# One layout and one set of sixteen moves for the turned probabilities, and new orders on three engines

## The edit

The turned and the moved probabilities of both groups lie in one tensor each (the high rows at tile columns 0 to 7, the low rows at 8 to 11), and sixteen moves per unit carry both, after the unit's last turn. VectorE makes the last turns one after another. ScalarE rounds the moved probabilities after exponentials 6 and 4 of the next slot, except for the high rows of an even slot's unit, which it rounds at that slot's end. GpSimd takes the weights of q and k after the high rows and the low rows behind them; the scaling of `wo_raw` by `ga_row` goes to VectorE. The prologue, the calls of the loops and the tail, adapted in the same way, are cut.

```diff
...
@@ -116,7 +116,10 @@
         k_lo = sb("k_lo", [P, S], F32R, attn)
         with ExitStack() as early:
             x_sb = sb("x_sb", [P, NG, TPG, D], F32, early)
-        turned = [sb(f"turned{g}", [P, 4, 4 * (g + 1), 4, Q4], F32, attn) for g in range(NG)]
+
+        KT = 3 * TPG
+        turned_all = sb("turned", [P, 4, KT, 4, Q4], F32, attn)
+        turned = [turned_all[:, :, QT:KT], turned_all[:, :, 0:QT]]
         probs = sb("probs", [P, 2 * S], F32, attn)
         with ExitStack() as early:
             wmod_a = sb("wmod_a", [P, 2, DC, D], F32, early)
@@ -135,10 +138,9 @@
             x_b1 = sb("x_b1", [P, NG, TPG, D], F32, early)
             h1_hi = sb("h1_hi", [P, DC, S], F32R, early)
             h1_lo = sb("h1_lo", [P, DC, S], F32R, early)
-        pT_hi, pT_lo = [None, None], [None, None]
-        for g in range(NG):
-            pT_hi[g] = sb(f"pT_hi{g}", [P, 4, 4 * (g + 1), 4, Q4], F32R, attn)
-            pT_lo[g] = sb(f"pT_lo{g}", [P, 4, 4 * (g + 1), 4, Q4], F32R, attn)
+        pT_hi_all = sb("pT_hi", [P, 4, KT, 4, Q4], F32R, attn)
+        pT_lo_all = sb("pT_lo", [P, 4, KT, 4, Q4], F32R, attn)
+        pT_hi, pT_lo = ([pT[:, :, QT:KT], pT[:, :, 0:QT]] for pT in (pT_hi_all, pT_lo_all))
         ga_row = sb("ga_row", [P, D], F32, attn)
         attn.close()
 
@@ -365,15 +367,15 @@
                              w_attn[bass.ds(head, 2), :, 2 * D:3 * D].rearrange("k p n -> p k n")) \
                   .then_inc(wv_loaded, 16)
 
-            def move_probs(U, g):
-
-
-                sp.wait_ge(turn_done, QT * U + (QT if g == 0 else TPG))
+            def move_probs(U):
+
+
+                sp.wait_ge(turn_done, QT * U + QT)
                 for row in range(4):
                     for col in range(4):
-                        sp.dma_start(pT_lo[g][Q4 * col:Q4 * (col + 1), row].bitcast(F32).rearrange("p j t i -> p (j t i)"),
-                                     turned[g][Q4 * row:Q4 * (row + 1), col].rearrange("p j t i -> p (j t i)")) \
-                          .then_inc(p_moved[g], 16)
+                        sp.dma_start(pT_lo_all[Q4 * col:Q4 * (col + 1), row].bitcast(F32).rearrange("p j t i -> p (j t i)"),
+                                     turned_all[Q4 * row:Q4 * (row + 1), col].rearrange("p j t i -> p (j t i)")) \
+                          .then_inc(p_moved, 16)
 
             def slot(U, head=None, wo_head=None, pair=None):
 
@@ -381,8 +383,7 @@
                     load_qk(U + 2, head)
                 if wo_head is not None:
                     load_wo(U, wo_head)
-                move_probs(U, 1)
-                move_probs(U, 0)
+                move_probs(U)
                 if pair is not None:
                     load_wv(*pair)
 
@@ -541,14 +541,11 @@
                 nc.gpsimd.tensor_tensor(flat(wv_lo), flat(wv_raw), flat(wv_hi).bitcast(F32), ALU.subtract) \
                   .then_inc(wv_split, 1)
 
-            def split_wo(u, b, out_before):
-
-                pool.wait_ge(wo_loaded, 16 * (u + 1))
-                pool.wait_ge(ga_loaded, 16 * (b + 1))
-                nc.gpsimd.tensor_tensor(wo_raw[:, :], wo_raw[:, :], ga_row[:, :], ALU.mult).then_inc(wo_scaled, 1)
+            def split_wo(u, out_before):
+
+                pool.wait_ge(wo_scaled, u + 1)
                 if out_before is not None:
                     pool.wait_ge(bank_filled, out_before)
-                pool.wait_ge(wo_scaled, u + 1)
                 round_to(wo_hi[:, None, :], wo_raw[:, None, :]).then_inc(wo_rounded, 1)
                 pool.wait_ge(wo_rounded, u + 1)
                 nc.gpsimd.tensor_tensor(wo_lo[:, :], wo_raw[:, :], wo_hi[:, :].bitcast(F32),
@@ -560,39 +557,40 @@
                     nc.gpsimd.tensor_tensor(p_part(pT_lo, g, part), p_part(pT_lo, g, part).bitcast(F32),
                                             p_part(pT_hi, g, part).bitcast(F32), ALU.subtract).then_inc(p_lo_done, 1)
 
-            def slot(U, par, b=0, b_wo=None, pair=None):
-                split_qk(U + 1, first_of(U - 1, 1 - par) + PROJ[Q0] + 1)
-                split_wo(U - 1, b if b_wo is None else b_wo, first_of(U, par) + OUT_LOW + 4)
+            def slot(U, par, pair=None, has_qk=True):
+                split_probs(U - 1, 0)
+                split_wo(U - 1, first_of(U, par) + OUT_LOW + 4)
                 if pair is not None:
                     split_wv(pair)
                 split_probs(U, 1)
-                split_probs(U, 0)
+                if has_qk:
+                    split_qk(U + 2, first_of(U, par) + PROJ[Q0] + 1)
 
             split_qk(0, None)
             pool.wait_ge(lnT_done, DC * NG)
-            for g in range(NG):
-                nc.gpsimd.memset(turned[g][:, :, :, :, :], 0.0).then_inc(turned_zeroed, 1)
+            nc.gpsimd.memset(turned_all[:, :, :, :, :], 0.0).then_inc(turned_zeroed, 1)
             split_qk(1, FIRST_Q0 + 1)
             split_wv(0)
             split_probs(0, 1)
+            split_qk(2, SECOND_Q0 + 1)
             split_probs(0, 0)
-            split_qk(2, SECOND_Q0 + 1)
-            split_wo(0, 0, None)
+            split_wo(0, None)
...
@@ -703,7 +701,7 @@
                                   bias=nmax[:, i:i + 1], accum_out=rsum[:, par, i:i + 1]).then_inc(exp_done, 1)
 
             def p_round(U, g):
-                act.wait_ge(p_moved[g], MOVES * U + MOVES)
+                act.wait_ge(p_moved, MOVES * U + MOVES)
                 for part in P_PARTS[g]:
                     nc_act.activation(p_part(pT_hi, g, part), p_part(pT_lo, g, part).bitcast(F32), ACT.Copy) \
                           .then_inc(p_hi_done, 1)
@@ -722,8 +720,11 @@
 
                 softmax_exp(U, par, 7)
                 softmax_exp(U, par, 6)
+                if par == 0:
+                    p_round(U - 1, 1)
                 softmax_exp(U, par, 5)
                 softmax_exp(U, par, 4)
+                p_round(U - 1, 0)
                 z_round(at + PV_HIGH, 1, bank_of(par, PV_HIGH))
                 softmax_exp(U, par, 3)
                 softmax_exp(U, par, 2)
@@ -735,10 +736,9 @@
                 proj(K0)
                 proj(K1)
                 proj(Q1)
-                p_round(U, 1)
                 proj(Q0)
-                p_round(U, 0)
                 if par == 0:
+                    p_round(U, 1)
                     for k in range(4):
                         v_round(at + V_PAIR + k, k, bank_of(par, V_PAIR + k))
 
@@ -971,9 +970,9 @@
                 g = i // TPG
                 dve.wait_ge(exp_done, QT * U + QT - i)
                 if first:
-                    dve.wait_ge(turned_zeroed, NG)
-                elif i % TPG == TPG - 1:
-                    dve.wait_ge(p_moved[g], MOVES * U)
+                    dve.wait_ge(turned_zeroed, 1)
+                elif i == QT - 1:
+                    dve.wait_ge(p_moved, MOVES * U)
                 v.transpose(turned[g][:, :, 0:i + 1, i % TPG, :].rearrange("p c j i -> p j c i"),
                             probs_tile(i).rearrange("p (j c k) -> p j c k", c=4, k=Q4)).then_inc(turn_done, 1)
 
@@ -991,7 +990,14 @@
                 v.scalar_tensor_tensor(out=acc[:, t], in0=bank, scalar=rinv[:, par, t:t + 1], in1=acc[:, t],
                                        op0=ALU.mult, op1=ALU.add).then_inc(bank_emptied, 1)
 
-            def slot(U, par, low_out=True, has_next=True, low_ready=lambda: None, high_ready=lambda: None):
+            def scale_wo(u, b):
+
+                dve.wait_ge(wo_loaded, 16 * (u + 1))
+                dve.wait_ge(ga_loaded, 16 * (b + 1))
+                v.tensor_tensor(wo_raw[:, :], wo_raw[:, :], ga_row[:, :], ALU.mult).then_inc(wo_scaled, 1)
+
+            def slot(U, par, b=0, low_out=True, has_next=True, low_ready=lambda: None, high_ready=lambda: None):
+
                 at = first_of(U, par)
                 halves = rounded_before(U, par)
                 M = lambda i: row_max(U, i)
@@ -1014,6 +1020,7 @@
                     low(t)
                 low_ready()
                 T(6)
+                scale_wo(U - 1, b)
                 M(5)
                 M(4)
                 T(5)
@@ -1025,12 +1032,12 @@
                 M(1)
                 M(0)
                 T(3)
+                T(2)
+                T(1)
+                T(0)
                 if not has_next:
                     for t in range(2):
                         high(t, 6 + t)
-                    T(2)
-                    T(1)
-                    T(0)
                     for t in range(2, TPG):
                         high(t, 6 + t)
                     for t in range(TPG):
```

More of the change, by code:

```diff
@@ L291, in block_kernel @@
         turn_done = sem("turn_done")
-        p_moved = [sem(f"p_moved{g}") for g in range(NG)]
+        p_moved = sem("p_moved")
         p_hi_done = sem("p_hi_done")
@@ L466, in _ @@
               .then_inc(g_row_loaded, 16)
-            for g in range(NG):
-                sp.wait_ge(p_moved[g], MOVES * ATT)
+            sp.wait_ge(p_moved, MOVES * ATT)
             for g in range(NG):
@@ L577, in _ @@
```

(35 more changed lines are left out.)

## The program it belongs to

```python
mod = (_silu(L0_c) @ L0_wmod).reshape(2, 6, 1, -1)
sa, ca, ga, sb, cb, gb = (mod[:, i] for i in range(6))
h = _layernorm(x) * (1 + ca) + sa
k, q, v = (einsum('ihd,bpd->biph', W, h) for W in (W_K, W_Q, W_V))
scores = einsum('biph,biqh->biqp', k, q)          # causal mask
attn = softmax(masked / sqrt(128), axis=-1)
z = einsum('biqp,biph->biqh', attn, v)
x = x + ga * einsum('df,bqf->bqd', W_O, z_flat)
# then: layer norm, router, 2 shared and 6 routed experts, x + gb * ffn
```

## Baseline

| what | value |
|---|---|
| time, median of 3 runs (lowest to highest) | 1886.37 us (1879.57 to 1887.34) |
| profiled execution: its time / span of the trace | 1884.81 us / 1883.0 us |
| TensorE busy | 1729.8 us (92%) |
| GpSimd, VectorE, ScalarE busy | 805.2, 1052.4, 666.7 us |
| idle of TensorE before the scores' matmuls (L1397), put down to ScalarE's exponentials (L702) | 104.8 us |
| granted clock of TensorE, mean | 0.958 |
| moves per unit, and the queue's time for one | 32, 0.59 us |
| exponential of tile 5 in two odd slots that follow one another | starts at 590.29 and 669.16 us |
| one pair of slots (the difference) | 78.9 us |
| first high output projection of the odd and of the even slot | starts at 595.40 and 633.04 us |
| last four turns of the odd slot (tiles 3 to 0) | 598.35 to 604.34 us, between other work |
| last four turns, their own durations | 0.70, 0.57 and, two together, 0.63 us |

### Profiler output for the unedited kernel

The page is one execution under the profiler, slowest core; times in us unless marked ns, Lnnn a source line. Parts: engine busy times, 40 slices in busy tenths (PEclk is TensorE's granted clock), DMA queues, the critical chain, the costliest instruction groups (busy, mean ns, idle before and its releaser), DMA issues.

```text
span 1883.0 us, 25840 instructions
## 1 busy us (share of the span) xinstructions
PE 1729.8 (92%) x8544; PEld 1457.7 (77%) x8544; DVE 1052.4 (56%) x1780; ACT 666.7 (35%) x1329; POOL 805.2 (43%) x581
## 2 busy tenths in 40 slices
PE   6988898988989889898998989889799999999998
PEld 3677797877978778687887878778666788888886
DVE  5755666557665576565656655576755333333335
ACT  5443343433434333434343434434552111111111
POOL 2156554465544655445565445654732202211200
PEclk8999999999999999898999989999998999999999
DMA  7644335443454456444433444335510000000002
GB/s 257 209 103 103 95 100 125 109 106 87 108 123 110 108 174 184 113 119 109 107 95 100 109 117 107 102 84 146 146 45 34 6 29 34 33 0 33 0 0 89
DMA packets 80626, 181.71 MB, mean 96 GB/s; under 512 B 18855, under 2 KB 18855, under 8 KB 79550
## 3 DMA queue, kind: packets, MB, share of 16 engines
q1 hardware_dynamic: 80574, 181.04, 35.0%
HBM read 69.81 MB, written 10.50 MB: 43 GB/s over the span
## 4 chain that ended last, share of the span: by engine, by line
PE 51%; SPq 21%; DVE 13%; issue 6%; ACT 5%; DMA 3%; DVEq 0%; ACTq 0%
SPq L374 21%; PE ps_x L1328 10%; PE ps_x L1329 10%; PE ps_x L1330 10%; PE ps_s L1328 5%; PE ps_s L1397 5%; PE ps_s L1330 5%; PE ps_s L1329 5%; DVE nmax L967 3%; DVE acc L991 2%; DMA pT_lo<-turned 2%; DVE turned L977 2%; DVE ps_s L965 1%; ACT pT_hi L708 1%; ACT probs L702 1%
## 5 line engine op out<-in xcount | busy, mean ns | idle before, releaser
L560 POOL TENSOR_TENSOR pT_lo<-pT_lo,pT_hi 128x512 fp32r<-128x512 f32 (+2 forms) x320 | 365.9, 1178 | 584.1 <-ACT pT_hi L708 584.0
L702 ACT ACTIVATE probs<-ps_s,nmax 128x1024 f32<-128x1024 f32 (+7 forms) x256 | 189.4, 740 | 325.5 <-DVE nmax L967 320.3
L708 ACT ACTIVATE pT_hi<-pT_lo 128x512 fp32r<-128x512 f32 (+2 forms) x320 | 159.9, 575 | 222.4 <-DMA pT_lo<-turned 222.4
L977 DVE STREAM_TRANSPOSE turned<-probs 128x1024 f32<-128x1024 f32 (+7 forms) x256 | 193.7, 767 | 76.4 <-ACT probs L702 76.0
L1397 PE MATMUL ps_s<-k_hi,q_hi 128*128 128x384 f32 (+5 forms) x384 | 125.5, 384 | 108.6 <-ACT probs L702 104.8
L1328 PE MATMUL ps_x<-hT_hi,wqk_hi 128*128 128x512 f32 x512 | 200.1, 391 | 2.4 <-DVE hT_lo L914 2.4
L1329 PE MATMUL ps_x<-hT_lo,wqk_hi 128*128 128x512 f32 x512 | 199.5, 390 | 0.0
L1330 PE MATMUL ps_x<-hT_hi,wqk_lo 128*128 128x512 f32 x512 | 199.4, 389 | 0.0
L967 DVE TENSOR_REDUCE nmax<-ps_s 128x1 f32<-128x1024 f32 (+7 forms) x256 | 194.1, 758 | 8.7
L991 DVE SCALAR_TENSOR_TENSOR acc<-ps_x,rinv,acc 128x512 f32<-128x512 f32 x256 | 177.4, 726 | 0.0
L1397 PEld LDWEIGHTS ps_s<-k_hi,q_hi 128*128 128x128 f32 x384 | 77.5, 211 | 125.7 <-ACT probs L702 108.9
(11 more groups left out here) (171 smaller groups left out, 4098.5 us busy)
## 6 DMA issues: line engine op xcount, KB each, us to landing
pT_lo<-turned SPq DMA_DIRECT2D x512, 128.0 KB, 2.3
pT_lo<-turned SPq DMA_DIRECT2D x512, 64.0 KB, 2.0
wqk_raw<-w_attn SPq DMA_DIRECT2D x32, 512.0 KB, 3.5
wf_land<-w_routed SPq DMA_DIRECT2D x6, 1538.0 KB
wv_raw<-w_attn SPq DMA_DIRECT2D x16, 512.0 KB, 3.6
wo_raw<-w_attn SPq DMA_DIRECT2D x32, 256.0 KB, 3.0
wmod_a<-w_mod SPq DMA_DIRECT2D x4, 1024.0 KB, 10.9
acc<-x_in SPq DMA_DIRECT2D x4, 1024.0 KB, 6.9
```

The lines of the kernel that those rows point to most:

```text
L560: nc.gpsimd.tensor_tensor(p_part(pT_lo, g, part), p_part(pT_lo, g, part).bitcast(F32), p_part(pT_hi, g, part).bitcast(F32), ALU.subtract). ...
L702: nc_act.activation(probs_tile(i).rearrange("p (a n) -> p a n", n=n), score_tile(i), ACT.Exp, bias=nmax[:, i:i + 1], accum_out=rsum[:, par ...
L708: nc_act.activation(p_part(pT_hi, g, part), p_part(pT_lo, g, part).bitcast(F32), ACT.Copy) \
L977: v.transpose(turned[g][:, :, 0:i + 1, i % TPG, :].rearrange("p c j i -> p j c i"), probs_tile(i).rearrange("p (j c k) -> p j c k", c=4, k ...
```

## Timing with the edit

The kernel now needs 5.5% more time.

The changed kernel takes 1989.81 us (median of 4 runs, 1986.64 to 1991.41) against 1886.86 us: a ratio of 1.055, 95% interval 1.052 to 1.058, 103 us slower. The profiled execution has a span of 1989.1 us.

A forecast was written before the change was run, and what follows sets the result against it. It took GpSimd's chain behind the later-landing moves to bound the loop, turning the 8 us a pair into waits: 4 to 5 us more per pair, less some clock, times 15, plus 55 us, giving 1940 us, range 1885 to 1980.

The forecast's parts named there:

- The old wait for ScalarE would go and turn into one for GpSimd: Attention loop, odd-to-even turn: the 5.8 us queueing behind ScalarE's rounding goes; the 8 us become waits for GpSimd.
- The even slot's chain, 19.2 us from the first rounding to wo: GpSimd behind the moves: 19.2 us in all; the even head's first high output projection 1.3 to 2.5 us later per pair.
- The moves would land near 616: All moves start after the last turn, about 600.2, and carry 3.1 MB at 207 GB/s, DMA share 0.92.
- The odd slot would be 2.8 us late: Odd head: low rounding behind exponential 4, then low part and wo, 3.4 + 2.4 us; wo about 2.8 us late.
- Less some clock given back: Loop: granted clock 0.50 after the gap costs some 2.3 us; some clock given back is deducted, its size not stated.
- The sum, 55 us in fifteen pairs: Attention loop: 4 to 5 us more per pair, less some clock given back, times 15, plus 55 us.
- The tail: Stretch behind the loop: the prediction names no cost for it; its sum counts fifteen pairs only.
- The way to the other side: GpSimd's chain hidden, only 1.8 us wait returns: 6.2 us a pair won, about 1795 us; faster by over 0.5% given 0.12.

## Looking back

### Why the prediction was right in its direction and too low in its size

The change took 1989.8 us against 1886.9: 103 us more. I had forecast 1940 us, 1885 to 1980. **The main cause is the order on GpSimd**: behind the landing of the moves one serial chain now leads to the output projection (high part 8.5 us, weights of q and k 4.3, low part 3.3, wo 2.4 in an even slot), and TensorE waits 106.8 us for it in the values. Moving the weights alone out of that chain, into a stretch in which GpSimd is idle, took 51 of the 103 us off; with ScalarE rounding the low rows of the odd slots before exponentials 5 and 4 as well, 78 us were gone. Of the 25 that were left, 12 are in the thirty slots that stand for the loop and 6 behind them, by the traces. The loss isn't idle time alone: in the loop TensorE's idle time grew by 37.5 us and its busy time by 51.4, as matmuls of the values ran slower behind their waits or had small gaps between them.

- **The old wait for ScalarE would go and turn into one for GpSimd: right.** TensorE's idle time behind the exponentials fell from 104.8 to 24.6 us, and 106.8 us behind GpSimd's low parts came up.
- **The even slot's chain, 19.2 us from the first rounding to wo (its terms as rounded add up to 19.1): right.** It took 19.5 us in the pair that I had looked at (655.68 to 675.21). From the odd slot's first high output projection to the even slot's it was 39.4 us instead of 37.6, 1.8 more; 1.3 to 2.5 were forecast.
- **The moves would land near 616, 15.8 us behind the last turn: a little short.** They took 17.1 us (638.59 to 655.68), at a DMA share of 1.00. Exponential 6 was done only 0.5 us before, so this cost little by itself.
- **The odd slot would be 2.8 us late: this term was mis-sized.** From the even slot's first high output projection to the odd slot's it was 46.1 us instead of 41.1, so 5.0 more. I had started the low rounding from the old place of exponential 4. But the rounding of V now waits behind the high rows' moves, so that the first row maximum began 28.6 instead of 27.5 us behind the even slot's first high output projection, 1.1 us; and VectorE scales wo ahead of row maximum 5, so that exponential 5 came 7.9 instead of 7.3 us behind exponential 7, 0.6 us. From exponential 4 on, the part that I had priced, 3.4 us came instead of 2.8. I read these queues for GpSimd and not for the two engines ahead of it. With the scaling moved behind turn 5 alone the kernel took 1989.5 us, no less. But in the three odd slots in which the clock stayed up this gave 0.6 us; in most others a spell at half clock took more than that back (34.4 us a slot instead of 33.4). What the rounding of V costs by itself was not tried.
- **"Less some clock given back": wrong.** The mean granted clock went from 0.958 to 0.951, and in the thirty slots it was 0.95 in both kernels. One wait of 5.8 us a pair became several of 0.6 to 3.8 us, and the clock fell behind them too (0.71 in a window of an even slot).
- **The sum, 55 us in fifteen pairs: too low by 34 us.** The thirty slots took 88.8 us more, 5.9 a pair, where I had said 4 to 5 and then used 3.7.
- **The tail was left out of the sum, and so put at nothing.** From the start of the last exponential of tile 7, 14.9 us more were spent: ScalarE waits 9.0 us for the last single set, with a layer norm behind it, and TensorE 7.4 us for that. With two sets of moves this stretch was 11.4 us shorter. The 14.9 us added to the forecast make 1955 us.
- **The way to the other side, 1795 us with GpSimd's chain hidden from TensorE, did not come about.** The altered orders came part of the way: with the weights first, the low rounding early and two sets of moves the kernel takes 1874.0 us.

The single set of moves, a part of the change that looks like a cause, is none in the loop as long as GpSimd's chain is as long as this: with two sets, all else as changed, the thirty slots took 1289.9 us against 1283.6. Once the chain is short it binds: with the weights first and the low rounding early, two sets took 38 us off, and ScalarE's wait of 2.4 us for the moves in the even slots was gone. So the same part cost 8 us under one order and 38 under another. Not tried was the single set under the old orders. That two sets gave nothing in the loop of the changed kernel, where 2 us a pair were expected, the trace shows in part: its even slots took 0.4 us less on average, but five odd slots with a granted clock of 0.95 took 35.0 us instead of 33.4, and the one long odd slot in the middle of the loop took 4.2 us more (49.6 us). Why the clock fell in those five isn't shown.

The Trainium skill, "TensorE: Matmul & The Clock Gate", section "What's actually happening", has it that the array's default state is throttled and that activity releases it. The windows agree: the granted clock was 0.50 behind the idle stretch of the kernel before, 0.71 over 5 us around the end of a wait of 3.8 us in the kernel after, and 1.00 where TensorE was busy throughout and had no such wait just before (600 to 605 us before, 644 to 649 us after). A busy TensorE isn't at once a fast one: in the kernel with the later scaling it was fully busy at 0.50 right behind a wait (640 to 642 us).

### What to carry to other kernels

When an engine is relieved of a wait by a new order, follow every queue that the same work passes through up to its last reader, and put beside each piece what its place in the queue does to the piece behind it: here 4.3 us of weights, not urgent and with an idle stretch of 21 us just before, stood between two urgent pieces and cost 51 us. Look whether an engine's idle stretch ends where the urgent chain begins, and put what isn't urgent there. Fewer, later DMAs cost this loop nothing that the runs show while another chain was longer, so judge them again after that chain has been cut, and price the tail, where they cost 11 us, apart from the loop. And when an edit gives no time back, look at the granted clock slot by slot before its theory is dropped: here 0.6 us a slot was won and lost again to the clock.

### What the runs showed of the hardware

- Moves from partition to partition within SBUF went at 207 GB/s in pieces of 128 KB (DMA share 0.92) and at 219 GB/s in pieces of 192 KB (share 1.00). Half as many, larger moves thus saved little: sixteen of 192 KB took 13.8 us to issue, a median of 0.9 us each, where the thirty-two of before took 0.59 us each; and a move took a median of 4.0 us to land instead of 2.3 and 2.0.
- VectorE's product of two SBUF tensors (128x512) took 0.65 us while GpSimd was idle and 1.53 us beside GpSimd's subtraction for the high rows, in the same trace:

```profile
625.50 0.65 DVE L997 TENSOR_TENSOR wo_raw<-wo_raw,ga_row 128x512 f32<-128x512 f32 x1
...
660.54 1.53 DVE L997 TENSOR_TENSOR wo_raw<-wo_raw,ga_row 128x512 f32<-128x512 f32 x1
```

  The Trainium skill, "SBUF — State Buffer", section "Who interferes with whom", says that a VectorE instruction with two SBUF inputs contends with a GpSimd instruction that reads SBUF. The row at 660.54 agrees with that, but not every such meeting costs time: with the scaling moved behind turn 5 the product took 0.65 us while GpSimd was in the midst of the same subtraction, and that took 8.52 us, no less than the 8.50 us beside the slow product:

```profile
660.35 8.52 POOL L557 TENSOR_TENSOR pT_lo<-pT_lo,pT_hi 128x1024 fp32r<-128x1024 f32 x6 [22.18 <-ACT pT_hi L706]
...
666.24 0.65 DVE L997 TENSOR_TENSOR wo_raw<-wo_raw,ga_row 128x512 f32<-128x512 f32 x1
```
